# The pairwise products of a recommendation tower cut into eighths and alternated with parts of the first two layers, with another order of the opening table loads

## The edit

The products of a tile are done in four pieces of 8 groups instead of one or two. The second half of layer 1 is cut into thirds (2 matmuls each) and layer 2 into quarters (2 matmuls each), and these alternate with the pieces; layer 3 moves behind the last piece of the second tile. The products of the first tile now end before the first quarter of layer 2, and the next tile's begin after it. In the first step the load of table 3 is put ahead of the broadcast ids, and the load of table 4 between their two parts. The number of instructions for the computation stays the same.

```diff
--- before.py
+++ after.py
@@ -36,6 +36,9 @@
 
 RING = 5
 KH = KMAX // 2
+
+
+PIECES = 4
 
 GS = P // 4
 YC = PAIR // 4
@@ -202,10 +205,12 @@
             load_table(1)
             load_ids(0, 1)
             load_table(2)
+            load_table(3)
             sp.wait_ge(s_idsu, 16)
             load_onehot_ids(EARLY, IDA, s_idb[0])
+            load_table(4)
             load_onehot_ids(IDA, NOH, s_idb[1])
-            for f in range(3, 8):
+            for f in range(5, 8):
                 load_table(f)
             load_next_ids(0, 0)
             for f in range(8, NOH):
@@ -489,19 +494,19 @@
                     ins = pe.transpose(tb[(s * TG + g) % 2][:, j * P:j * P + P], rows[s][:, AT[g] + j, :], ident[:, :])
                 ins.then_inc(s_t, 1)
 
-            def gram_products(p, s, half=None):
-                if half != 1:
+            def gram_products(p, s, piece):
+                if piece == 0:
                     pe.wait_ge(s_tf, group(p, s, TG))
                     if s == 0:
                         pe.wait_ge(s_xf, lookup_number(p, NOH))
 
                     wait(pe, s_zt, p * 2 + s)
-                for g in range(GS) if half is None else range(half * GS // 2, (half + 1) * GS // 2):
+                for g in range(piece * GS // PIECES, (piece + 1) * GS // PIECES):
                     for q in range(4):
                         at = (GS * q + g) * NF
                         ins = pe.matmul(gb[GP * q:GP * q + GP, GP * g:GP * g + NF], emb[s][:, at:at + GP],
                                         emb[s][:, at:at + NF], start=True, stop=True)
-                if half != 0:
+                if piece == PIECES - 1:
                     ins.then_inc(s_g, 1)
 
             def transpose_inputs(p, s):
@@ -514,24 +519,27 @@
                     ins = pe.transpose(mb[s][:, c * P:c * P + P], zin[s][:, c * P:c * P + P], ident[:, :])
                 ins.then_inc(s_zx, 1)
 
-            def layer1(p, u):
-                pe.wait_ge(s_w1, 16 * 4)
-                pe.wait_ge(s_hf, p * 2 + 2)
-                for c in (2 * u, 2 * u + 1):
-                    for k in range(KC):
-                        n = P if k < KC - 1 else LAST
-                        ins = pe.matmul(mb[u][:, (c % 2) * PAIR:(c % 2 + 1) * PAIR], w1s[0:n, k, c * P:c * P + P],
-                                        h0[0:n, k, :], start=(k == 0), stop=(k == KC - 1))
-                ins.then_inc(s_m, 1)
-
-            def layer2(p, c):
-                if c == 0:
+            def layer1(p, u, third):
+
+                if third == 0:
+                    pe.wait_ge(s_w1, 16 * 4)
+                    pe.wait_ge(s_hf, p * 2 + 2)
+                for i in (2 * third, 2 * third + 1):
+                    c, k = 2 * u + i // KC, i % KC
+                    n = P if k < KC - 1 else LAST
+                    ins = pe.matmul(mb[u][:, (c % 2) * PAIR:(c % 2 + 1) * PAIR], w1s[0:n, k, c * P:c * P + P],
+                                    h0[0:n, k, :], start=(k == 0), stop=(k == KC - 1))
+                if third == 2:
+                    ins.then_inc(s_m, 1)
+
+            def layer2(p, c, half):
+                if c == 0 and half == 0:
                     pe.wait_ge(s_w2, 16 * 3)
                     pe.wait_ge(s_mf, p * 3 + 2)
-                for k in range(H1 // P):
+                for k in (2 * half, 2 * half + 1):
                     ins = pe.matmul(mb[0][:, c * PAIR:(c + 1) * PAIR], w2s[:, k, c * P:c * P + P], h1[:, k, :],
                                     start=(k == 0), stop=(k == H1 // P - 1))
-                if c == H2 // P - 1:
+                if c == H2 // P - 1 and half == 1:
                     ins.then_inc(s_m, 1)
 
             def layer3(p):
@@ -548,9 +556,11 @@
                     if f > 0:
                         transpose_rows(0, (f - 1) // TG, (f - 1) % TG)
                     lookup(0, f)
-                gram_products(0, 0)
+                for piece in range(PIECES):
+                    gram_products(0, 0, piece)
                 transpose_rows(0, 1, TG - 1)
-                gram_products(0, 1)
+                for piece in range(PIECES):
+                    gram_products(0, 1, piece)
 
             def step(p):
                 transpose_rows(p, 0, 0)
@@ -563,7 +573,8 @@
                 lookup(p, 2)
                 transpose_rows(p, 0, 3)
                 lookup(p, 3)
-                layer1(p - 1, 0)
+                for third in range(3):
+                    layer1(p - 1, 0, third)
                 transpose_rows(p, 0, 4)
                 lookup(p, 4)
                 lookup(p, 5)
@@ -576,14 +587,14 @@
                 transpose_rows(p, 1, 3)
                 lookup(p, 9)
                 transpose_rows(p, 1, 4)
-                layer1(p - 1, 1)
-                gram_products(p, 0, 0)
-                layer2(p - 1, 0)
-                gram_products(p, 0, 1)
-                layer2(p - 1, 1)
-                gram_products(p, 1, 0)
+                for third in range(3):
+                    layer1(p - 1, 1, third)
+                    gram_products(p, 0, third)
+                gram_products(p, 0, 3)
+                for i in range(4):
+                    layer2(p - 1, i // 2, i % 2)
+                    gram_products(p, 1, i)
                 layer3(p - 1)
-                gram_products(p, 1, 1)
 
             def tile_layer1(s):
                 pe.wait_ge(s_hf, NPAIR * 2 - 1 + s)
```

## The computation

```python
e = jnp.stack([tbl_0[ids[:, 0]], tbl_1[ids[:, 1]], ..., tbl_26[ids[:, 26]]], axis=1)   # 2048 x 27 x 128
interactions = jnp.einsum('bnd,bmd->bnm', e, e)
z = interactions[:, i, j]                       # i, j: upper triangle of 27 x 27, 351 values
h = jnp.concatenate([z, dense_ctx], axis=1)     # 2048 x 367
h = jnp.maximum(h @ W_top1 + b_top1, 0.0)       # 512
h = jnp.maximum(h @ W_top2 + b_top2, 0.0)       # 256
y = h @ W_top3                                  # 1
```

## The kernel as it stood

| what | value |
|---|---|
| time, median of 3 | 393.35 us (393.15 to 393.39) |
| profiled execution: its time / span | 389.8 us / 388.0 us |
| busy: TensorE matmuls | 344.6 us (89%) |
| busy: VectorE / ScalarE / GpSimd | 263.9 (68%) / 171.8 (44%) / 260.9 us (67%) |
| chain of waits that ended last | TensorE 81%, VectorE 6%, DMA 5% |
| first transposes of steps 2 to 7 start at | 120.32, 162.98, 205.50, 247.99, 290.53, 332.97 us |
| last gather on GpSimd ends in the stretch | 340 to 365 us |
| loads of tables 3 and 4 issued | from 12.38 us, for 6.23 us |
| VectorE makes the last one-hot blocks of the first step | until about 52.7 us |

### One profiled run, no edit

How to read it: one execution, slowest core, us unless ns; L and a number is a source line. 1 busy time by engine, 2 the same in 40 slices (tenths; PEclk the granted TensorE clock), 3 DMA queues, 4 the chain that set the end, 5 groups by cost and what they waited for, 6 DMA issues and landing times.

```text
span 388.0 us, 15063 instructions
## 1 busy us (share of the span) xinstructions
PE 344.6 (89%) x6312; PEld 317.7 (82%) x6312; DVE 263.9 (68%) x771; ACT 171.8 (44%) x247; POOL 260.9 (67%) x280
## 2 busy tenths in 40 slices
PE   0647675599998999999999999999999999999986
PEld 0646564599977998799979998899879997899876
DVE  2949993398925995399827993599629992697031
ACT  2237830165514653266415562466417561455332
POOL 6777777777777777777777777777777777750000
PEclk9969997599999999999999999999999999999999
DMA  6599962322223242232223232223223222410000
GB/s 165 133 233 223 232 143 57 86 58 61 80 59 90 55 85 53 58 88 61 76 56 90 52 85 54 63 79 84 55 55 89 57 81 54 88 42 0 0 0 3
DMA packets 27052, 30.87 MB, mean 80 GB/s; under 512 B 10181, under 2 KB 21061, under 8 KB 27034
## 3 DMA queue, kind: packets, MB, share of 16 engines
q0 software_dynamic: 8704, 17.84, 17.6%
q1 hardware_dynamic: 6698, 8.01, 8.8%
q10 hardware_dynamic: 11632, 4.76, 5.9%
HBM read 30.55 MB, written 0.05 MB: 79 GB/s over the span
## 4 chain that ended last, share of the span: by engine, by line
PE 81%; DVE 6%; DMA 5%; issue 4%; SPq 2%; ACT 1%
PE xb L481 39%; PE gb L502 14%; PE mb L523 9%; PE tb L489 8%; PE mb L532 7%; DVE onehot L276 4%; DMA raw<-tbl 3%; DVE tab L259 2%; DMA ids_u<-ids 2%; PE mb L514 1%; SPq L185 1%; PE xb L594 1%; PE mb L542 1%; DMA ids<-ids_t 1%; PE mb L618 1%
## 5 line engine op out<-in xcount | busy, mean ns | idle before, releaser
L238 POOL DMA_INDIRECT rows<-tbl,idx x272 | 260.1, 956 | 84.3 <-issue 78.0
L276 DVE TENSOR_SCALAR onehot<-idb,rown 125x256 fp32r<-125x256 uint16 x688 | 213.9, 387 | 3.5 <-PE xb L481 3.2
L481 PE MATMUL xb<-onehot,tab 125*128 125x256 f32 x1408 | 192.5, 292 | 17.1 <-DVE onehot L276 17.1
L481 PEld LDWEIGHTS xb<-onehot,tab 125*128 125x128 f32 x1408 | 177.8, 195 | 19.9 <-issue 17.3
L341 ACT ACTIVATE emb<-tb 128x384 f32<-128x384 f32 (+1 forms) x80 | 88.1, 1101 | 34.8 <-PE tb L489 34.0
L333 ACT ACTIVATE emb<-xb 128x256 f32<-128x256 f32 x80 | 55.9, 699 | 66.8 <-PE xb L481 66.3
L285 DVE STREAM_TRANSPOSE zrow<-gb 128x864 f32<-128x864 f32 x16 | 17.3, 1083 | 93.2 <-PE gb L502 93.2
L502 PEld LDWEIGHTS gb<-emb 128*32 128x32 f32 x4096 | 46.4, 111 | 27.6 <-issue 22.2
L502 PE MATMUL gb<-emb 128*32 128x27 f32 x4096 | 55.8, 197 | 12.3 <-issue 7.4
L489 PE MATMUL tb<-ident,rows 128*128 128x128 f32 x272 | 45.0, 281 | 10.0 <-DMA rows<-tbl,idx 7.0
L489 PEld LDWEIGHTS tb<-ident,rows 128*128 128x128 f32 x272 | 32.7, 144 | 10.6 <-DMA rows<-tbl,idx 7.2
(11 more groups left out here) (44 smaller groups left out, 61.5 us busy)
## 6 DMA issues: line engine op xcount, KB each, us to landing
idb<-ids_u ACTq DMA_DIRECT2D x14, 320.0 KB
rows<-tbl,idx POOLq DMA_INDIRECT x272, 2.5
raw<-tbl SPq DMA_DIRECT2D x4, 448.0 KB
raw<-tbl SPq DMA_DIRECT2D x3, 560.0 KB
h<-tbl SPq DMA_DIRECT2D x2, 448.0 KB
h<-tbl SPq DMA_DIRECT2D x1, 560.0 KB
w1s<-w SPq DMA_DIRECT2D x1, 512.0 KB, 7.8
w2s<-w SPq DMA_DIRECT2D x1, 512.0 KB
```

What stands on the lines that cost most here:

```text
L238: pool.indirect_dma_start(out=rows[s][:, j, :], out_offset=None, in_=tables[f][:, :], in_offset=bass.IndirectOffsetOnAxis(ap=idx[s][:, f:f ...
L276: ins = dve.tensor_scalar(onehot[slot][:, i, :], these, rown[:, tcol[KT[f]] + t:tcol[KT[f]] + t + 1], None, ALU.is_equal)
L481: ins = pe.matmul(bank[:, 0:PAIR], tab[f][:, part, t, :], onehot[slot][:, i, :], start=(t == 0 and part == 0), stop=(t == KT[f] - 1 and pa ...
```

## A guess before measuring

TensorE was taken as the limit from 75 us to the end. The loop's 12.6 us back less 9.8 us of costs nets 2.8 us, the opening adds 2 us: 4.8 us less, 388.5 us, range 383.5 to 395.5.

## Timing with the edit

The edit cost 0.99% of the run time.

The changed kernel takes 396.48 us (median of 5, 395.91 to 398.26) against 393.15 us (median of 5, 391.62 to 393.39): 1.0099 times as long by the means (1.0085 by the medians), 95% interval 1.0067 to 1.0131. It is slower by 1.0%. The two profiled executions lie further apart than the medians: 394.7 us of span against 388.0.

A forecast was written before the change was run, and what follows sets the result against it.

The forecast's parts named there:

- The expected gain: Products in the six loop steps with gathers: short pieces behind layer work run near full rate, returning 2.1 us per step, 12.6 us.
- The 2.67 us read as excess: Products of one loop step: half tiles exceed the last step's 1.21 us by 0.54 us three times and 1.05 us once.
- The price of a cut: TensorE, layer pieces between products: 0.20 us per insertion, 0.8 us for four more in each step.
- the prediction had 1.4: Each of seven steps: insertions and both new waits together cost 1.4 us, 9.8 us in all.
- The wait for VectorE's turn: Next tile's products behind one layer 2 quarter: 0.43 us to the turn's start, 1.08 us work, against about 1.1: 0.3 us.
- The wait of layer 3 for ScalarE: Layer 3 at the step's end: waits for ScalarE's 0.84 us behind only 0.61 us of products, 0.3 us.
- The opening: Opening loads: table 3's load leaves about 3 us earlier, gathered rows and bandwidth also limit, so 2 us are gained.
- The bound named for the other side: Loop products: gathers' traffic causes the excess whatever the order, nothing returns, 401 us; half returning, 395 us; slower 0.26.

## Afterwards

### Why the prediction was wrong

The main cause, outright: in a step of the loop the new order adds 1.9 to 2.1 us to TensorE's own chain (pieces that cost more when cut, and two waits that were not there), and gives back only 0.6 to 0.8 us of the 2.5 us that the gathers' slowing costs. With GpSimd gathering only 10 of the 34 row sets per step, a step takes 40.05 us in the old order and 42.15 us in the new; with all gathers 42.5 and 43.8 us. The last step, where no gathers run beside the products, grew by 1.9 us. The new product order with the old loads takes 1.6% longer than before (0.9% to 2.3%), the new load order alone 0.7% less (0.25% to 1.1%), and together they give 0.9%, against the measured 1.0%.

- *The expected gain: that the excess of the products over their undisturbed length came from instructions arriving too slowly, out of a small store that refills during large matmuls, so that short pieces run near full rate, 2.1 us back per step.* This is the step that failed. The observation was right: half a tile's products took 1.75 us beside the gathers and 1.22 us in the middle of the loop when most of the gathers were taken away, and the kernel became 3.6% faster. The 2.67 us read as excess were somewhat too much: behind layer 3 the stretch is 1.61 us long even with few gathers, not 1.21. But the cure was wrong: cut into quarters with a layer piece of about 1.05 us before each, single quarters still took 0.69 to 0.94 us (0.68 or 0.69 us without gathers), and the two adjacent ones 1.74 to 2.01 us (1.22 us). 0.6 to 0.8 us came back instead of 2.1. Two uncut halves with nothing between them took 3.70 us, hardly more than twice the 1.76 us of a half behind layer work: a pause before the products buys little. The trace of before had only shown that the excess vanishes when the gathers stop. It had not shown that a pause removes it, and the estimate was built on that. What it is in the gathers that slows the products stays open (below).
- *The price of a cut, 0.20 us for each further layer piece between products.* The layer side was right: with few gathers layer 1 took 3.09 us in thirds against 2.69, and layer 2, its wait left out, 4.24 against 3.84: 0.8 us for four insertions. What was missing is the product side: a single quarter takes 0.68 us where half of a half is 0.61. The 2.10 us with few gathers are made up of 0.8 us at the layers, 0.19 and 0.24 us in the two waits, 0.76 us at the products of a step (5.63 against 4.87 us; 0.23 of it in the first quarter, beside the one gather left there) and 0.1 us at layer 3. So a step costs 1.9 to 2.1 us more where the prediction had 1.4.
- *The wait for VectorE's turn (the copy that must empty the buffer before the next tile's products), 0.3 us.* Present, and larger: 0.48 to 0.74 us of idle time in steps 2 to 6, where with few gathers the quarter of layer 2 and the wait behind it are only 0.19 us longer than a quarter alone. The turn starts 0.47 us behind the last product in one step and 0.73 us in the next beside the gathers, and 0.11 us with few of them. The prediction's own terms (0.43 us to its start, 1.08 us of work, 1.1 us of layer 2) make 0.4 us and not 0.3, and the start came later than 0.43 us in the steps with the longer wait.
- *The wait of layer 3 for ScalarE, 0.3 us.* 0.21 to 0.23 us, right. Giving VectorE two quarters of layer 2 and ScalarE two product pieces took both waits and one cut away: the step fell to 42.66 us, 1.1 us less, and the kernel to 0.4% under the one before, with an interval that reaches 0.1% over it. That is not more than the new load order gives alone, and no order of the products that was tried made a step shorter than the old one's 42.5 us.
- *The opening, 2 us.* Right in kind, and in size within what the runs can tell: 2.7 us less with the new load order alone (1.0 to 4.3 us), 1.4 us by the medians of all executions. The split of table 3 moved from 25.32 to 20.88 us; most of that was lost again to gathered rows that arrive later beside the earlier loads: TensorE waited 12.9 us for them in the opening instead of 7.0, the longest at 43.81 us, for a gather that took 8.70 us to land.
- *The bound named for the other side was that the excess comes with the gathers whatever the order, nothing returns, and 401 us follow; with half of it returning, 395 us.* The case that came lies between them: about a third of the forecast gain returned, and 396.5 us were measured. That the same sum with a third gives about 397 us is in part luck: the price of a step was larger than the 1.4 us in it, and the first loop step, counted with the others, took no longer than before (45.61 against 45.75 us).

What is slowed, and by what way, stays open. The Trainium skill (SBUF — State Buffer, section "SBUF: two separate sides") holds that DMA and the engines' own ports don't contend, so that TensorE's reads would not suffer from the gathers' writes. The runs don't contradict this: they show that products beside gathers take 1.75 us and without them 1.22, and don't separate the gathers' data from GpSimd's work of issuing them or from the instruction supply. The skill (Runtime: NRT & Kernel Launch, section "Instruction fetch mechanics") says that each sequencer fetches its instructions through a DMA queue of its own, in blocks of 256, and that this is hidden since issue, at about 20 cycles an instruction, is slower than the fetch. Here 256 records (128 loads and 128 matmuls) issue in 1.22 us, 4.8 ns each, which is under 12 cycles even of the 2.4 GHz granted to TensorE, so this floor does not hold for them.

That the gathers slow such a fetch is a rival that no run was made for, but the trace of the kernel before speaks against it. The profile lists two DMA queues of the kind "instruction". From 75 to 120 us, the first step of the loop, they moved eight packets, 0.12 MB. In that step the products stop once for 0.85 us with nothing that they are seen to wait for, and in the same step with few gathers for 2.16 us, so a stop there does not need the gathers. From 205.5 to 290.5 us the two queues moved nothing, and the two steps in it took 42.5 us each, with 1.67 to 2.3 us for half a tile's products. So the slowing beside the gathers is there in steps without a fetch on these queues. Whether the profile lists every fetch, and what in the gathers slows the products, is not shown.

### What to carry to other kernels

Before cutting work finer to fill pauses, show that a pause speeds up what follows it; one trace row with and one without the suspected neighbour told only who slows it. When an order is cut finer, work out for each hand-over how much work is left between the producer's end and the consumer's start: two hand-overs that had been covered by a half of layer 2 and by half a tile's products were left with a quarter each, and both became waits on the bounding engine. Leave uncut the work that covers a hand-over, and cut where nothing waits; here that took 1.1 us off the step, and still did not beat the uncut order.

### What the runs showed of the hardware

- Small matmuls in dense rows (27 columns, 4.8 ns per record, loads counted) are slowed by some 40% beside a stream of indirect gathers (1.75 against 1.22 us), while 128x256 matmuls of layer 1 take 2.60 us for twelve records both with GpSimd busy for 1.99 us of them and, with few gathers, for 0.16 us:

```profile
169.67:172.27 2.60, 2.60 (x14) 2.23 (x13) 1.85 (x7) 0.68 (x1) 0.16 (x1) 1.00 0.08 25
```

- A small copy of VectorE is slowed too: the 128x169 copy behind the turn takes 0.32 to 0.42 us beside the gathers and 0.25 or 0.26 us with few, and the turn itself, 1.08 us, isn't. In the changed kernel and in the one with few gathers:

```profile
198.95 0.40 DVE L292 COPY zrow<-zrow 128x169 f32<-128x169 f32 x1
```

```profile
195.90 0.25 DVE L297 COPY zrow<-zrow 128x169 f32<-128x169 f32 x1
```

- Each change between products and layer matmuls costs TensorE about 0.1 us on either side: twelve records of layer 1 take 2.60 us among the lookups and 2.69 us with products behind them, and two layer 2 matmuls (4 records) take 1.06 us between products, where four take 1.93 us.
- In the first step of the loop, and only there, the products stop without a wait that the profile shows (0.85 us in the kernel before, 2.16 us with few gathers), while the instruction queues move eight packets; two later steps, 205.5 to 290.5 us, have none.
